# Sums of exponentials by source node: float32 one-hot products replaced by bfloat16 ones over thirteen-column pieces

## What was changed

A piece has 13 columns instead of 4 (124 pieces instead of 403) and four buffers are taken in turn instead of two. The one-hot of the low bits is written as bfloat16. Each exponential is split beforehand into three bfloat16 parts; the one-hot of the high bits is multiplied by all three, so that a product has 147 columns of bfloat16 instead of 49 of float32. The three sums are added at the end. The buffers lie in `pd` instead of `weights`, so VectorE waits for the store of the paddings that reads `pd`, and the reload of `pd` waits for the sums.

```diff
-        self.piece = max(c for c in range(1, 7) if self.cols % c == 0)
+        self.piece = max(c for c in range(1, 14) if self.cols % c == 0)
...
+            sp.wait_ge(out_summed, 1)
             sp.dma_start(pd[:, 0:NI * FIELDS], bins_dst.rearrange("(p n) f -> p (n f)", p=P)).then_inc(bins_loaded_d, 16)
...
+            rest = tmp_i.bitcast(F32)
+            link(v.tensor_copy(exp_3[:, 0, :], out_exp))
+            link(v.tensor_tensor(rest, out_exp, exp_3[:, 0, :], ALU.subtract))
+            link(v.tensor_copy(exp_3[:, 1, :], rest))
+            link(v.tensor_tensor(exp_3[:, 2, :], rest, exp_3[:, 1, :], ALU.subtract))
+            dve.wait_ge(pads_stored, 16)
...
             def piece(at):
                 cols = bass.ds(at.g * PC, PC)
                 dve.wait_ge(piece_used, at.g + 1)
-                v.tensor_tensor(high_exp[:, at.slot, :, :], iota[0:LANES, 0:NB].unsqueeze(1).to_broadcast([LANES, PC, NB]),
-                                high_c[:, cols].unsqueeze(2).to_broadcast([LANES, PC, NB]), ALU.is_equal).then_inc(high_made, 1)
-                v.tensor_tensor(low_hot[:, at.slot, :, :], iota[0:LANES, 0:P].unsqueeze(1).to_broadcast([LANES, PC, P]),
-                                low_c[:, cols].unsqueeze(2).to_broadcast([LANES, PC, P]), ALU.is_equal)
+                v.tensor_tensor(high_hot[:, at.two, :, :], iota[:, 0:NB].unsqueeze(1).to_broadcast([P, PC, NB]),
+                                high_c[:, cols].unsqueeze(2).to_broadcast([P, PC, NB]), ALU.is_equal).then_inc(high_made, 1)
+                v.tensor_tensor(low_hot[:, at.slot, :, :], iota[:, 0:P].unsqueeze(1).to_broadcast([P, PC, P]),
+                                low_c[:, cols].unsqueeze(2).to_broadcast([P, PC, P]), ALU.is_equal)
                 dve.wait_ge(high_made, at.g + 1)
-                v.tensor_tensor(high_exp[:, at.slot, :, :], high_exp[:, at.slot, :, :],
-                                out_exp[:, cols].unsqueeze(2).to_broadcast([LANES, PC, NB]), ALU.mult).then_inc(piece_made, 1)
-
-            run_pass(dve, [(0, piece)], count=COLS // PC, ring=2)
+                v.tensor_tensor(parted[:, at.slot, 0:PC * 3 * NB].rearrange("p (c k b) -> p c k b", c=PC, k=3),
+                                high_hot[:, at.two, :, :].unsqueeze(2).to_broadcast([P, PC, 3, NB]),
+                                exp_3[:, :, cols].rearrange("p k c -> p c k").unsqueeze(3).to_broadcast([P, PC, 3, NB]),
+                                ALU.mult).then_inc(piece_made, 1)
+
+            run_pass(dve, [(0, piece)], count=COLS // PC, ring=TURNS)
...
                 for c in range(PC):
-                    last = mm(p_sum[:, 0:NB], low_hot[:, at.slot, c, :], high_exp[:, at.slot, c, :], start=False, stop=False)
+                    last = mm(p_sum[:, 0:3 * NB], low_hot[:, at.slot, c, :], parted[:, at.slot, c * 3 * NB:(c + 1) * 3 * NB],
+                              start=False, stop=False)
                 last.then_inc(piece_used, 1)
```

More of the change, by code:

```diff
@@ L36 @@
 LN_EPS = 1e-5
+TURNS = 4
 NORM_EPS = 1e-12
@@ L110, in gnn_program @@
         PC = pl.piece
-        weights = sb("weights", [P, max(3 * WCOLS // 2, COLS + 2 * PC * (P + NB))])
+        weights = sb("weights", [P, max(3 * WCOLS // 2, COLS)])
         pd = sb("pd", [P, max(NI * FIELDS, 2 * D * D)], I32)
@@ L124, in gnn_program @@
         typ_b = weights[0:LANES, 0:COLS].bitcast(I32)
-        o = COLS + 2 * PC * P
-        low_hot = weights[0:LANES, COLS:o].rearrange("p (s c n) -> p s c n", s=2, c=PC)
-        high_exp = weights[0:LANES, o:o + 2 * PC * NB].rearrange("p (s c n) -> p s c n", s=2, c=PC)
+        o = TURNS * (PC * P // 2)
+        low_hot = pd[:, 0:o].bitcast(BF16).rearrange("p (s c n) -> p s c n", s=TURNS, c=PC)
+        even = PC * 3 * NB + PC * 3 * NB % 2
+        parted = pd[:, o:o + TURNS * even // 2].bitcast(BF16).rearrange("p (s m) -> p s m", s=TURNS)
+        o += TURNS * even // 2
+        assert o + 2 * PC * NB <= NI * FIELDS
+        high_hot = pd[:, o:o + 2 * PC * NB].bitcast(F32).rearrange("p (s c b) -> p s c b", s=2, c=PC)
+        exp_3 = Z[:, COLS:COLS + 3 * COLS // 2].bitcast(BF16).rearrange("p (k c) -> p k c", k=3)
         low_c, high_c = hot_c, bin_c
@@ L252, in gnn_program @@
         less_guard, exps_made, tails_made = sem("less_guard"), sem("exps_made"), sem("tails_made")
-        high_made, piece_made, piece_used, out_summed = sem("high_made"), sem("piece_made"), sem("piece_used"), sem("out_summed")
+        exps_split, high_made, piece_made, piece_used, out_summed = sem("exps_split"), sem("high_made"), sem("piece_made"), sem("piece_used"), sem("out_summed")
         wide_set, masked, joined, numbered, reduced = sem("wide_set"), sem("masked"), sem("joined"), sem("numbered"), sem("reduced")
@@ L797, in piece @@
                 dve.wait_ge(piece_used, at.g + 1)
-                v.tensor_tensor(high_exp[:, at.slot, :, :], iota[0:LANES, 0:NB].unsqueeze(1).to_broadcast([LANES, PC, NB]),
-                                high_c[:, cols].unsqueeze(2).to_broadcast([LANES, PC, NB]), ALU.is_equal).then_inc(high_made, 1)
-                v.tensor_tensor(low_hot[:, at.slot, :, :], iota[0:LANES, 0:P].unsqueeze(1).to_broadcast([LANES, PC, P]),
-                                low_c[:, cols].unsqueeze(2).to_broadcast([LANES, PC, P]), ALU.is_equal)
+                v.tensor_tensor(high_hot[:, at.two, :, :], iota[:, 0:NB].unsqueeze(1).to_broadcast([P, PC, NB]),
+                                high_c[:, cols].unsqueeze(2).to_broadcast([P, PC, NB]), ALU.is_equal).then_inc(high_made, 1)
+                v.tensor_tensor(low_hot[:, at.slot, :, :], iota[:, 0:P].unsqueeze(1).to_broadcast([P, PC, P]),
+                                low_c[:, cols].unsqueeze(2).to_broadcast([P, PC, P]), ALU.is_equal)
                 dve.wait_ge(high_made, at.g + 1)
-                v.tensor_tensor(high_exp[:, at.slot, :, :], high_exp[:, at.slot, :, :],
-                                out_exp[:, cols].unsqueeze(2).to_broadcast([LANES, PC, NB]), ALU.mult).then_inc(piece_made, 1)
-            run_pass(dve, [(0, piece)], count=COLS // PC, ring=2)
+                v.tensor_tensor(parted[:, at.slot, 0:PC * 3 * NB].rearrange("p (c k b) -> p c k b", c=PC, k=3),
[3 more added lines that the diff above has]
+            run_pass(dve, [(0, piece)], count=COLS // PC, ring=TURNS)
             dve.wait_ge(out_summed, 1)
             link(v.tensor_copy(out_sum[:, :], p_sum[:, 0:NB]))
+            for k in range(1, 3):
+                link(v.tensor_tensor(out_sum[:, :], p_sum[:, k * NB:(k + 1) * NB], out_sum[:, :], ALU.add))
             v.memset(x_sb[:, :, :], 0.0).then_inc(x_cleared, 1)
@@ L1080, in _ @@
             last.then_inc(block_made, 1)
-            pe.sem_inc(piece_used, 2)
-            mm(p_sum[:, 0:NB], ones[:, :], zeros[:, 0:NB], start=True, stop=False)
+            pe.sem_inc(piece_used, TURNS)
+            mm(p_sum[:, 0:3 * NB], zeros[0:1, :], iota[0:1, 0:3 * NB], start=True, stop=False)
             def sum_piece(at):
@@ L1088, in sum_piece @@
                 for c in range(PC):
-                    last = mm(p_sum[:, 0:NB], low_hot[:, at.slot, c, :], high_exp[:, at.slot, c, :], start=False, stop=False)
+                    last = mm(p_sum[:, 0:3 * NB], low_hot[:, at.slot, c, :], parted[:, at.slot, c * 3 * NB:(c + 1) * 3 * NB],
+                              start=False, stop=False)
                 last.then_inc(piece_used, 1)
-            run_pass(pe, [(0, sum_piece)], count=COLS // PC, ring=2)
-            mm(p_sum[:, 0:NB], ones[:, :], zeros[:, 0:NB], start=False, stop=True).then_inc(out_summed, 1)
+            run_pass(pe, [(0, sum_piece)], count=COLS // PC, ring=TURNS)
+            mm(p_sum[:, 0:3 * NB], zeros[0:1, :], iota[0:1, 0:3 * NB], start=False, stop=True).then_inc(out_summed, 1)
             def work(ps_):
```

## The computation

```python
# 6250 nodes with 64 features, 206250 edges src -> dst
def _segment_softmax(vals, idx, num_segments):
    seg_max = jax.ops.segment_max(vals, idx, num_segments=num_segments)
    e = jnp.exp(vals - seg_max[idx])
    seg_sum = jax.ops.segment_sum(e, idx, num_segments=num_segments)
    return e / seg_sum[idx]
# first layer
incoming_norm = _segment_softmax(edge_attrs, to_, n)
outgoing_norm = _segment_softmax(edge_attrs, from_, n)   # its sums by source node are what changes
messages = jnp.sqrt(incoming_norm * outgoing_norm)[:, None] * x[from_]
out = jax.ops.segment_sum(messages, to_, num_segments=n)
# then an attention layer run twice, and two layers with weights by edge type
```

## Where the time went without the edit

| what | us |
|---|---|
| time, median of 3 runs | 15376.29 (15374.93 to 15376.41) |
| the profiled execution's own time | 15372.1 |
| its span | 15370.3 |
| scatters to `bins_dst` (L473), first to last start | 276.5 to 2564.1 |
| `pd` loaded back from `bins_dst`, issued at | 2566.29 |
| sums by source node (L798 to L1093), about | 852 to 1542 |
| last of the first table's work on VectorE (L999), start | 1597.67 |
| a bfloat16 product of 128x128 on the page (L1101), mean | 0.311 |

### Profiler output for the unedited kernel

The page is one execution under the profiler, slowest core; times in us unless marked ns, Lnnn a source line. Parts: engine busy times, 40 slices in busy tenths (PEclk is TensorE's granted clock), DMA queues, the critical chain, the costliest instruction groups (busy, mean ns, idle before and its releaser), DMA issues.

```text
span 15370.3 us, 195668 instructions
## 1 busy us (share of the span) xinstructions
PE 7687.5 (50%) x42241; PEld 6430.1 (42%) x42242; DVE 6346.8 (41%) x24650; ACT 2627.5 (17%) x9787; POOL 9663.7 (63%) x9933
## 2 busy tenths in 40 slices
PE   0079001444445666666666666666544443644443
PEld 0079000333334555555545555555433333333333
DVE  7877100222225666656666666666411111311111
ACT  0000000000002333333333333333300000200000
POOL 2788777777775555555545555555477777377776
PEclk9999999999999999999999999999755555655555
DMA  1000000111112111111121111111311112411112
GB/s 29 5 4 4 18 5 24 26 26 26 26 26 23 19 19 19 19 19 19 19 22 19 19 19 19 19 19 19 81 26 26 26 26 26 147 26 26 26 26 27
DMA packets 404858, 391.63 MB, mean 25 GB/s; under 512 B 223352, under 2 KB 232824, under 8 KB 404056
## 3 DMA queue, kind: packets, MB, share of 16 engines
q0 software_dynamic: 317504, 279.59, 12.2%
q1 hardware_dynamic: 72554, 103.12, 2.1%
q10 hardware_dynamic: 14316, 4.81, 0.2%
HBM read 286.97 MB, written 94.12 MB: 25 GB/s over the span
## 4 chain that ended last, share of the span: by engine, by line
POOL 41%; issue 25%; PE 22%; DVE 7%; DVEq 2%; DMA 1%; POOLq 1%; ACT 0%; SPq 0%; ACTq 0%
POOL Z L488 30%; POOL bins_dst L473 11%; PE ps L1135 9%; PE ps L1110 6%; DVE pay_d L937 2%; PE ps L1101 2%; PE ps L1116 2%; PE ps L1118 2%; DVEq L317 1%; PE ps L1175 1%; DVE prod L868 1%; DVE Z L856 1%; DVEq L937 1%; PE ps L1126 1%; DVE gmax L882 1%
## 5 line engine op out<-in xcount | busy, mean ns | idle before, releaser
L488 POOL DMA_INDIRECT Z<-table,idx x4986 | 4713.1, 945 | 3536.5 <-ACT idx L528 2126.4
L1147 PE MATMUL ps<-Z,hot_f 128*128 128x65 f32 x9972 | 2555.3, 426 | 4739.5 <-DVE Z L925 2119.2
L1147 PEld LDWEIGHTS ps<-Z,hot_f 128*128 128x128 f32 x9972 | 2250.4, 326 | 5048.6 <-issue 5048.6
L861 DVE TENSOR_TENSOR hot_f<-iota,pd 128x384 f32<-128x384 f32 x1662 | 932.6, 561 | 5682.4 <-PE ps L1147 4702.4
L1135 PE MATMUL ps<-Z,hot_f 128*128 128x65 f32 x6648 | 1704.3, 427 | 1375.7 <-DVE pay_d L937 1375.6
L473 POOL DMA_INDIRECT bins_dst<-slot_d x1612 | 1797.5, 1115 | 696.8 <-issue 491.1
L1135 PEld LDWEIGHTS ps<-Z,hot_f 128*128 128x128 f32 x6648 | 1500.8, 326 | 1518.7 <-issue 1486.8
L488 POOL DMA_INDIRECT Z<-table_b,idx x1662 | 1568.3, 944 | 704.2 <-issue 703.0
L488 POOL DMA_INDIRECT Z<-table_a,idx x1662 | 1569.1, 944 | 668.4 <-issue 666.0
L528 ACT COPY idx<-pd 128x3 int32 x2770 | 535.7, 195 | 6774.5 <-DMA Z<-table,idx 1933.6
L937 DVE SCALAR_TENSOR_TENSOR pay_d<-pay_d,keep,ps 128x65 f32 x3324 | 930.6, 280 | 1488.2 <-issue 799.1
(11 more groups left out here) (190 smaller groups left out, 7908.5 us busy)
## 6 DMA issues: line engine op xcount, KB each, us to landing
Z<-table,idx POOLq DMA_INDIRECT x4986, 2.5
table_b<-pay_d SPq DMA_DIRECT2D x196, 256.0 KB, 3.7
Z<-table_a,idx POOLq DMA_INDIRECT x1662, 2.4
Z<-table_b,idx POOLq DMA_INDIRECT x1662, 2.5
bins_dst<-slot_d POOLq DMA_INDIRECT x1612, 2.1
table_a<-pay_d SPq DMA_DIRECT2D x98, 256.0 KB, 2.1
slot_d<-pay_d SPq DMA_DIRECT2D x62, 91.0 KB, 1.9
bins_dst<-pd SPq DMA_DIRECT2D x1, 4986.0 KB, 13.2
```

The lines of the kernel that those rows point to most:

```text
L488: nc.gpsimd.indirect_dma_start(rows[:, at.slot, j, 0:width], None, ps_.table, bass.IndirectOffsetOnAxis(ap=idx[:, at.slot, j:j + 1], axis= ...
L861: v.tensor_tensor(hot_f[:, at.two, :, :], iota[:, 0:P].unsqueeze(1).to_broadcast([P, ITEMS, P]), nodes, ALU.is_equal).then_inc(hot_f_direc ...
L1147: last = mm(node_sums[:, bass.ds(at.known[j], ROW)], hot_f[:, at.two, j, :], given, start=False, stop=False)
```

## Timing with the edit

Change in run time: +0.36%.

| | kernel before | changed kernel |
|---|---|---|
| time, median (range) | 15375.34 us (15372.63 to 15378.57, 8 runs) | 15432.61 us (15426.66 to 15435.23, 8 runs) |
| ratio, 95% interval | 1 | 1.0036 (1.0026 to 1.0047) |
| span of the profiled execution | 15370.3 | 15430.8 |
| sums by source node end, about | 1542 | 1430 |
| last scatter to `bins_dst`, start | 2564.1 | 2646.4 |

The account below looks back on a forecast made before the run. The prediction took GpSimd's scatters, held by VectorE's two-input instructions, to bound the path to the first pass. It summed 579 + 198 - 690 = 87 us more, giving 15460 us, between 15415 and 15500.

Parts of the forecast that it names:

- the sums are off the path: Changed stage: sums end at about 1542 us, the first pass waits for the last scatter at 2564 us; shortening alone gains nothing.
- VectorE would set the pace at 4.6 us a piece: Sums by source node: VectorE instructions run back to back, 0.74, 1.81 and 2.07 us; 124 pieces take 573 us.
- The stated rule: VectorE instruction lengths in the sums: 1.02 ns an element plus some 0.08 us of start.
- a scatter comes to its end 0.83 us after the instruction that holds it: GpSimd scatters beginning under two-input VectorE instructions: each ends 0.83 us after that instruction, even when another follows at once.
- two are freed in a piece: GpSimd during the sums: scatters freed after the second and third VectorE instructions, about 250 in 579 us.
- The sum of 87 us more on the path: Scatters before the first pass: 579 us stage plus 198 us for 157 later scatters, minus 690 us before.
- The rival: Third VectorE instruction, bfloat16 output, does not hold GpSimd: three scatters a piece, 15300 us; faster by over 0.2% given 0.11.
- some 75 us less: Gain over the kernel before if three scatters a piece ran during the sums, 372 in 573 us.
- the 6 us for the splitting: Splitting the exponentials: some 6 us added to the 573 us of the pieces, making a 579 us stage.
- The time, 15460 us: Whole changed kernel: predicted 15460 us, with 0.82 for slower.
- the range: Whole changed kernel: predicted time between 15415 and 15500 us.
- The way of counting: Scatters during the sums: each freed only at a VectorE instruction's end, the next asking 1.25 us later; two a piece.

## Looking back

### Why the prediction was right, and where its sum was off

The main cause of the measured outcome: in the changed kernel VectorE runs long two-input instructions (`tensor_tensor`, up to 2.13 us) without a gap. A scatter of GpSimd that meets one is held to its end and takes 1.75 or 2.23 us instead of 0.96, and the first pass over the edges waits for the last scatter. The sums end 112 us sooner, but GpSimd makes one scatter in 2.27 us meanwhile instead of 1.69, so the last starts 82 us later (2646.4 against 2564.1 us). With one-input instructions of the same number and length in their place (which leave out the one-hots, so that the sums are wrong) the scatters took 0.96 us each, and the sorted edges were loaded back 257 us sooner. With the same work cut into pieces of four columns, VectorE as busy, they were loaded back 138 us sooner, and the kernel took 15310.3 us, 61 us less than the kernel before.

- That the sums are off the path: right. They ended at about 1430 us instead of 1542, and nothing in the end time followed. The new wait of the reload for the sums cost nothing, since they end 1.2 ms before it.
- That VectorE would set the pace at 4.6 us a piece, TensorE no longer: right, 4.59 us, and 13 bfloat16 products in 1.78 us. The stated rule, 1.02 ns an element and 0.08 us, does not give the stated lengths: it gives 0.73, 1.78 and 2.03 us, 4.54 in all, and a sum of 77 us instead of 87. The stated 0.74, 1.81 and 2.07 us fit 1.04 ns an element. From start to start the trace has 0.74, 1.80 and 2.05 us.
- That a scatter comes to its end 0.83 us after the instruction that holds it, so that two are freed in a piece, about 250 in the stage: right, 249 from 860 to 1430 us. The Trainium skill's page "SBUF — State Buffer", section "Who interferes with whom", says that a VectorE instruction with two SBUF inputs contends with a GpSimd instruction that reads SBUF, and that `tensor_reduce` never contends; this case's traces agree with both (2.23 us under a `tensor_tensor`, 0.96 us under a reduction of the same length). The same section reports a probe in which `tensor_tensor` did not stall a DMA, and infers a reason. Here it does stall the indirect DMAs, and the measurement decides.
- The sum of 87 us more on the path: measured 82.2 us where the sorted edges are loaded back.
- The rival, that the third instruction with its bfloat16 output would not hold GpSimd, giving 15300 us: wrong. Scatters that begin under it take 1.75 us and end 0.83 us after it. (Its "some 75 us less" leaves out the 6 us for the splitting; with them it is 67.)
- The time, 15460 us, was 27 us too high. The sum was 5 us too high, and a term was missing: the two attention passes, which the diff does not touch, took 26.5 us less. The other stretches behind the scatters took 4.7 us more. Seventeen no-ops on VectorE and 42 one-column products on TensorE, put ahead of the passes in the kernel before, took 26 us from the same two passes and 24 us from the time (15347.6 against 15371.7 us). So it comes with the place of the passes' code and not with the new way of summing. Nothing in the sum foresaw this term; it was small enough to leave the time within the range.
- What the place of the code changes is seen in part. In these two passes, and almost nowhere else, the traces have DMA packets that load program code, five in a loop round; they stand at other places in the round in the changed kernel than before, and the kernel with the no-ops has the places of the changed one. The round took 65.7 us before and 65.3 us in both of the others. The Trainium skill's page "Runtime: NRT & Kernel Launch", section "Instruction fetch mechanics", says that a taken branch to code outside the fetched window forces a fetch before execution goes on. The trace agrees so far that VectorE stands idle for some 2.5 us about one such load in each round. How the places make up the 0.4 us was not shown.
- The way of counting is good to one scatter a piece and no better: for thirteen-column pieces alone, float32 and two buffers, the same sum gave 44 us more, and the run showed 43 us less where the edges are loaded back, since in half of the pieces a scatter slipped through at the joint of two instructions. In the changed kernel no request falls near a joint: the nearest comes some 0.6 us behind the start of an instruction. There the count held.

### What to carry to other kernels

Where GpSimd's indirect DMAs are on the path, ask of every change to VectorE's work beside them not how much sooner it ends, but how long its two-input instructions are and whether gaps are left between them: the same elements in instructions of 0.34 to 0.75 us instead of 0.80 to 2.13 us brought the load of the sorted edges 138 us forward here. Making the producer the bottleneck of an off-path stage can slow the path. And a difference of 0.16% (24 us) came from the place of the code alone; compare the unchanged stages before a cause is named.

### What the runs showed of the hardware that was not expected

- Not every instruction that names two inputs holds a scatter. In the kernel before, the scan of L746 names the same tile of `Z` twice, and its second operation is a bypass; whether the second input is read at all, no run shows. It runs beside a scatter that begins 0.07 us after it and still takes 0.96 us; the `tensor_tensor` of L752 makes it 1.33 us:

```profile
692.09 0.75 DVE L752 TENSOR_TENSOR Z<-Z 128x572 f32<-128x572 f32 x1
692.35 1.33 POOL L473 DMA_INDIRECT bins_dst<-slot_d  x1 [0.30 <-issue]
...
693.91 1.45 DVE L746 TENSOR_TENSOR_SCAN Z<-Z,bin_from 128x572 f32<-128x572 bf16 x1
693.98 0.96 POOL L473 DMA_INDIRECT bins_dst<-slot_d  x1 [0.30 <-issue]
```

- Conversions can hold a scatter as well, and it then ends sooner behind the instruction. Ahead of the first layer norm of the kernel before, a scatter that had begun 0.38 us before the conversion of L987 took 2.29 us and ended 0.12 us after it, not 0.83. The next met the subtraction of L988 and then the conversion of L989. It took 4.98 us and ended 0.11 us after L989 (1573.39):

```profile
1565.93 2.29 POOL L473 DMA_INDIRECT bins_dst<-slot_d  x1 [0.30 <-issue]
1566.31 1.79 DVE L987 CAST weights<-Z 128x3136 bf16<-128x3136 f32 x1 [20.28 <-DMA Z<-in_w_self]
1568.13 3.43 DVE L988 TENSOR_TENSOR Z<-Z,weights 128x3136 f32<-128x3136 f32 x1
1568.52 4.98 POOL L473 DMA_INDIRECT bins_dst<-slot_d  x1 [0.30 <-issue]
1571.60 1.79 DVE L989 CAST weights<-Z 128x3136 bf16<-128x3136 f32 x1
```

- Two passes whose code did not change went from 6171 us to 6145 us (0.4%) when other instructions were put ahead of them.
